# Attention B: the rounded high parts of the weights are written by transfers that GpSimd issues, in place of casts on VectorE

## The chip, the cores and the metric

The kernel is one program on 8 cores of one Trainium2 chip, with one launch. Each core computes half of the tokens of one of the four batches (two cores share a batch). The metric is the device time of the slowest core, in microseconds (us).

## What is computed

```python
x = x + attn_a(layernorm(x))      # 16 heads of 16, causal softmax
x = x + ffn(layernorm(x))         # ternary weights w1, w2, w3
x = x + attn_b(layernorm(x))      # the part that the change touches
x = x + ffn(layernorm(x))

# attn_b, 16 heads, DK = 64, DV = 128, tokens 512 x 256 per batch
queries, gates = split(tokens @ Wqg); keys, values = split(tokens @ Wkv)
queries, keys, values = l2norm(queries), l2norm(keys), l2norm(values)
attn = square(relu(1 - r * (1 - queries @ keys.T)))
out = tanh_norm(attn @ values) * tanh(silu(gates)) * exp(ls_hws)
return out @ Wo
```

## The kernel before, in words

Every matmul that takes float32 operands is done as three matmuls on rounded parts: an operand is split into a *high* part (rounded to fp32r, the format that TensorE multiplies at full speed) and a *low* part (the value less its high part, rounded in turn), and the products high·high, high·low and low·high are summed in PSUM (`split_product`, `project_out`).

The order of the work is written out by hand for each engine, with semaphores between them: each engine has one queue of instructions that it takes strictly in order. The stages are attention A (to about 86 us of the span), the first FFN (`ffn_pe(0)`, `ffn_dve(0)`), a LayerNorm and the selection of the core's own tokens, attention B, and the second FFN.

Attention B goes over 8 pairs of heads. In pass p of a loop from -1 to 8 the engines work on three pairs at once: similarities, squares and aggregates of pair p, projections and norms of pair p+1, and the output sums of pair p-1. The weights of a pair are one 128 x 1792 float32 block in DRAM, `wb[p]`: 1280 columns for keys, values and gates, 512 for the output. The query weights of two pairs are a 128 x 512 block `wq[p // 2]`.

How a pair's weights come in, before the change:
- SyncE (the queue SP) issues the transfers into `w_raw[p % 2]` and, for even p, `qw_raw` (L344, L351).
- VectorE rounds them with copies: `high_projections(p)` makes `w_hi` (128 x 1280) and for even p `qw_hi` (128 x 512), `high_out(p)` makes `wo_hi` (128 x 512). Those of pairs 0 and 1 stand in the first FFN, between its steps f = 2 and 4; those of pairs 2 to 7 in the loop: in pass p `high_out(p + 2)` between the two `gate_aggregate`, and `high_projections(p + 3)` as the last step.
- GpSimd (POOL) subtracts: `low_weights` makes `w_lo` in pieces of 512, 512 and 256 columns and `wo_lo`, `low_queries` makes `qw_lo`. Those of pairs 0 and 1 stand ahead of `ln_rstd_of(2)`, the inverse deviations of the LayerNorm behind the first FFN.

The small power functions that the loop needs are on POOL too, in the same queue: `ninv` (`output_norms`, pair p-1), `qinv` (`query_norms`), `kvinv` twice (`key_norms`, `value_norms`), and the low part `g_lo` of each head's gated output. VectorE waits for `ninv` between its first and its second square of a pass (`output_norm`), and for `qinv` behind the low parts of the keys (`queries_normalised`); TensorE transposes the normalised queries, and behind that stand its output product and its aggregates.

## Time and profile before

| | |
|---|---|
| median of 3 runs | 288.25 us (288.1 to 289.13) |
| device time of the profiled execution | 288.7 us |
| spans of its 8 cores | 281.9 to 286.6 us; core 6 is the longest |
| TensorE's granted clock, mean | 0.949 to 0.970 of full speed |
| transfers | 15.73 MB, all issued by SP but the instruction fetches |

The page shows one core; the rows of single instructions below are of core 6, whose span of 286.6 us is 2.1 us less than the device time. A time is counted from the first instruction of that core. The busy shares say how full an engine is over the whole span, not what the end waits for; that is read from the chain of work that ended last, and from the idle time in brackets ahead of an instruction.

### The profile page before, as it was taken

Reading aid. Unit: us, or ns where it says so; the run is one execution under the profiler, and the core shown is the slowest. Engines: PE = TensorE matmul, PEld = TensorE weight load, DVE = VectorE, ACT = ScalarE, POOL = GpSimd, SP = SyncE. Lnnn points to the kernel's source line nnn. Section 1 sums busy time; section 2 is a strip of 40 time slices with the busy share of each in tenths; the row PEclk is TensorE's granted clock in tenths of the full one; section 3 lists DMA queues with packets and bytes.
Section 4 is the critical chain, followed back from the end, with each engine's and each line's share of the span. In section 5 each row is a group of like instructions: output and inputs, shape, how many; then the busy total and the mean of one; then the engine's idle time right before and its main releaser. Section 6 shows DMA issues by size and latency. Waiting matters only on the chain.

```text
span 284.9 us, 4918 instructions; the slowest of 8 cores (281.9 to 286.6 us)
## 1 busy us (share of the span) xinstructions
PE 258.3 (91%) x1677; PEld 220.9 (78%) x1677; DVE 210.8 (74%) x512; ACT 162.5 (57%) x328; POOL 138.1 (48%) x150
## 2 busy tenths in 40 slices
PE   7799899999999978989997978989969989898895
PEld 6587586866687857878996977988959979797684
DVE  7698977877657897368699488597895895946553
ACT  8528268787642443378674591683843847665242
POOL 8442750005011289558674692855946829161300
PEclk9999869999999997999997995999969999999998
DMA  6928750000122234000022030040030000000001
GB/s 154 287 74 168 147 124 3 1 0 2 45 87 55 113 129 141 28 0 0 2 83 84 0 101 31 2 166 0 8 124 0 3 0 2 0 0 0 2 0 39
DMA packets 7400, 15.73 MB, mean 55 GB/s; under 512 B 1168, under 2 KB 4112, under 8 KB 7376
## 3 DMA queue, kind: packets, MB, share of 16 engines
q1 hardware_dynamic: 7376, 15.42, 18.6%
q8 instruction: 13, 0.21, 0.3%
q14 instruction: 11, 0.09, 0.1%
HBM read 12.80 MB, written 0.26 MB: 46 GB/s over the span
## 4 chain that ended last, share of the span: by engine, by line
PE 52%; DVE 22%; issue 10%; POOL 9%; ACT 3%; DMA 2%; SPq 1%; DVEq 0%; POOLq 0%; ACTq 0%
PE psum L1678 9%; PE psum L1246 6%; PE psum L1523 5%; PE psum L1277 4%; PE psum L1704 4%; PE psum L1358 3%; DVE attn L1070 3%; PE psum L1339 3%; DVE kst L1077 3%; PE psum L1380 3%; DMA U<-in_wqk 2%; PE psum L1536 2%; PE psum L1257 2%; DVE big_lo L1028 2%; POOL ninv L488 2%
## 5 line engine op out<-in xcount | busy, mean ns | idle before, releaser
L709 ACT ACTIVATE relu<-psum,bias,scale 128x256 f32<-128x256 f32 x64 | 31.8, 568 | 6.9 <-PE psum L1665 5.2
L445 POOL TENSOR_TENSOR w_lo<-w_raw,w_hi 128x512 fp32r<-128x512 f32 (+1 forms) x24 | 29.3, 1233 | 12.1 <-DVE w_hi L1010 12.1
L1678 PE MATMUL psum<-attn,vsb 128*128 128x256 f32 x128 | 34.5, 419 | 0.0
L909 DVE CUSTOM_DVE_ANT_0 xn<-psum,maskrow 128x512 f32<-128x512 f32 (+1 forms) x64 | 27.4, 487 | 6.3 <-PE psum L1339 5.8
L1070 DVE TENSOR_TENSOR attn<-relu 128x512 f32<-128x512 f32 x32 | 27.6, 869 | 4.3 <-ACT relu L709 4.1
L1678 PEld LDWEIGHTS psum<-attn,vsb 128*128 128x128 f32 x128 | 26.4, 216 | 3.6
L618 ACT ACTIVATE U<-psum 128x512 f32<-128x512 f32 (+1 forms) x48 | 22.0, 528 | 11.0 <-PE psum L1363 11.0
L480 POOL TENSOR_TENSOR kvinv<-kvss,expo 128x8 f32<-128x8 f32 x8 | 13.1, 1636 | 29.4 <-DVE kvss L1117 29.4
L495 POOL TENSOR_TENSOR g_lo<-gated,g_hi 128x256 fp32r<-128x256 f32 x16 | 12.9, 804 | 19.7 <-ACT g_hi L757 19.3
L1136 DVE TENSOR_TENSOR gated<-psum,gate 128x256 f32<-128x256 f32 x16 | 6.8, 424 | 19.0 <-ACT agg L751 19.0
L751 ACT ACTIVATE agg<-psum 128x256 f32<-128x256 f32 x16 | 6.1, 384 | 22.3 <-PE psum L1678 22.2
L1664 PE MATMUL psum<-q_hi,kst 128*128 128x256 f32 x64 | 17.0, 294 | 1.9 <-DVE q_lo L1170 1.4
L1358 PE MATMUL psum<-qs,ks 128*128 128x512 f32 (+1 forms) x64 | 18.1, 381 | 0.3 <-ACT U L618 0.3
L1339 PE MATMUL psum<-ks,qs 128*128 128x512 f32 (+1 forms) x64 | 16.7, 373 | 1.3 <-DVE mx L909 0.6
L1665 PE MATMUL psum<-q_lo,kst 128*128 128x256 f32 x64 | 16.1, 279 | 0.0
L1339 PEld LDWEIGHTS psum<-ks,qs 128*128 128x128 f32 x64 | 11.1, 208 | 5.8 <-issue 2.3
L1164 DVE SCALAR_TENSOR_TENSOR res<-psum,norm,res 128x256 f32<-128x256 f32 x32 | 14.0, 478 | 0.8 <-PE psum L1704 0.4
L1664 PEld LDWEIGHTS psum<-q_hi,kst 128*128 128x128 f32 x64 | 12.0, 188 | 3.1 <-DVE q_lo L1170 1.6
L688 ACT ACTIVATE fsig<-psum 128x512 f32<-128x512 f32 (+1 forms) x12 | 5.9, 491 | 14.3 <-PE psum L1523 14.3
L415 POOL TENSOR_SCALAR ks<-kpair,kmask,kones 128x512 fp32r<-128x512 f32 x12 | 9.5, 802 | 9.4 <-DMA qs<-U 9.4
L1704 PE MATMUL psum<-wo_hi,g_hi 128*128 128x256 f32 x32 | 11.8, 369 | 2.3 <-DVE res L1164 1.4
L474 POOL TENSOR_TENSOR qinv<-qss,expo 128x4 f32<-128x4 f32 x8 | 9.7, 1209 | 8.6 <-DVE qss L1086 8.4
(233 smaller groups left out, 801.5 us busy)
## 6 DMA issues: line engine op xcount, KB each, us to landing
w_raw<-in_wb SPq DMA_DIRECT2D x8, 896.0 KB, 5.0
ffn_raw<-in_w SPq DMA_DIRECT2D x3, 768.0 KB, 8.5
kpair<-U SPq DMA_DIRECT2D x9, 128.0 KB, 3.1
qs<-U SPq DMA_DIRECT2D x9, 128.0 KB, 3.5
qw_raw<-in_wq SPq DMA_DIRECT2D x4, 256.0 KB, 5.1
xres<-in_x SPq DMA_DIRECT2D x2, 256.0 KB, 3.1
U<-in_wqk SPq DMA_DIRECT2D x2, 256.0 KB, 6.1
U<-in_consts SPq DMA_DIRECT2D x2, 128.0 KB, 5.4
```

What stands on the lines that cost most here:

```text
L445: pool.tensor_tensor(w_lo[p % 2][:, at], w_raw[p % 2][:, at], w_hi[p % 2][:, at].bitcast(F32), ALU.subtract).then_inc(w_lo_set, 1)
L618: act.activation(PT[:, k % 2, g, 512 * j:512 * j + n], bank[P2_BANKS[j][0]][:, 0:n], ACT.Exp, scale=float(DH) ** -0.5).then_inc(p2_exp, 1)
L709: act.activation(relu[hh][:, j, :], bank[SIM_BANKS[j // 2]][:, (j % 2) * OWN:(j % 2 + 1) * OWN], ACT.Relu, bias=bias[p % 2][:, j, hh:hh + ...
L909: last = dve.tensor_tensor_reduce(masked[:, (3 * n + j) % 2, c:c + w], bank[to][:, c:c + w], maskrow[:, S - w:S], 1.0, -3.0e38, ALU.add, A ...
L1070: dve.tensor_tensor(attn[hh][:, 2 * i:2 * i + 2, :], r, r, ALU.mult).then_inc(attn_set, 1)
L1246: last = pe.matmul(to, left(k)[a], right(k)[b], start=(i == 0 and k == 0), stop=(i == 2 and k == KD - 1))
L1339: last = pe.matmul(to[:, c:c + (it + 1) * P], qs[:, n // PIECE, it * P:(it + 1) * P], ks[:, n, 0:(it + 1) * P], start=True, stop=True)
L1358: pe.matmul(to[:, c:c + w], ks[:, u, jt * P:(jt + 1) * P], qs[:, u // PIECE, jt * P:S], start=(c == 0), stop=False, skip_group_check=True)
L1664: pe.matmul(to, k_t[:, j * P:(j + 1) * P], q_hi[p % 2][:, hh, :], start=True, stop=False)
L1665: last = pe.matmul(to, k_t[:, j * P:(j + 1) * P], q_lo[p % 2][:, hh, :], start=False, stop=True)
L1678: last = pe.matmul(bank[AGG_BANKS[hh]][:, 0:OWN], vsb[p % 2][:, j, hh, :], attn[hh][:, j, :], start=(j == 0), stop=(j == TB - 1))
L1704: last = pe.matmul(to[:, t * DM:(t + 1) * DM], g[hh][:, tok], w[:, p % 3, hh, :], start=(i == 0), stop=(i == 2))
```

## The change

The high parts are no longer made by VectorE. GpSimd issues transfers from the same DRAM blocks straight into `w_hi`, `wo_hi` and `qw_hi`; source and destination have different types, and the values are rounded on the way. SP's transfers into `w_raw` and `qw_raw` stay, since the low parts are still made from them. So each weight is read from DRAM twice. Each transfer has a semaphore of its own, and POOL's subtractions wait for the raw and for the high block.

```diff
@@ SP
                 if p >= 2:
-                    sp.wait_ge(w_hi_set, 2 * (p - 1))
                     sp.wait_ge(w_lo_set, 4 * (p - 1))
@@ POOL
+            def load_high(p):
+                if p >= 2:
+                    pool.wait_ge(g_mm, p - 1)
+                    pool.wait_ge(kv_mm, 2 * (p - 1))
+                pool.dma_start(w_hi[p % 2][:, :], wb[p][:, 0:KD * PW]).then_inc(w_hi_in[p % 2], 16)
+
+            def load_high_out(p):
+                if p >= 3:
+                    pool.wait_ge(o_mm, 2 * (p - 2))
+                pool.dma_start(wo_hi[:, p % 3].rearrange("p h c -> p (h c)"), wb[p][:, KD * PW:]).then_inc(wo_hi_in[p % 2], 16)
+
+            def load_high_queries(p):
+                if p % 2 == 0:
+                    if p:
+                        pool.wait_ge(q_mm, p // 2)
+                    pool.dma_start(qw_hi[:, :], wq[p // 2]).then_inc(qw_hi_in, 16)
+
             def low_weights(p, first, n):
                 for c in range(first, first + n):
                     if c == first or c == 3:
-                        pool.wait_ge(w_hi_set, 2 * p + (2 if c == 3 else 1))
+                        pool.wait_ge(wb_in[p % 2], 16 * (p // 2 + 1))
+                        pool.wait_ge((wo_hi_in if c == 3 else w_hi_in)[p % 2], 16 * (p // 2 + 1))
...
+            pool.wait_ge(wq_set, 3)
+            load_high(0)
+            load_high_out(0)
+            load_high_queries(0)
+            load_high(1)
+            load_high_out(1)
             low_weights(0, 0, 4)
             low_queries(0)
             low_weights(1, 0, 4)
@@ POOL, in pass p
                 if cur:
                     gated_low(p, 1)
+                if ahead:
+                    load_high_out(p + 2)
+                if p + 3 < NPAIR:
+                    load_high(p + 3)
+                    load_high_queries(p + 3)
                 if p + 2 < NPAIR and p % 2:
                     query_norms(p + 2)
@@ VectorE: high_projections, high_out and their calls
-                dve.tensor_copy(w_hi[p % 2][:, :], w_raw[p % 2][:, 0:KD * PW]).then_inc(w_hi_set, 1)
-                    dve.tensor_copy(qw_hi[:, :], qw_raw[:, :]).then_inc(qw_hi_set, 1)
-                dve.tensor_copy(wo_hi[:, p % 3].rearrange("p h c -> p (h c)"), w_raw[p % 2][:, KD * PW:]).then_inc(w_hi_set, 1)
...
-                    if v == 0 and f in (2, 4):
-                        high_projections(f // 2 - 1)
-                        high_out(f // 2 - 1)
...
-                if cur and p + 2 < NPAIR:
-                    high_out(p + 2)
...
-                if p + 3 < NPAIR:
-                    high_projections(p + 3)
```

The first place is POOL's queue between the end of pass 1 and the middle of pass 2 (passes 3 and 4 read the same). This is before the change:

```order
L495 TENSOR_TENSOR g_lo<-gated,g_hi 128x256 [waits o_mm,g_hi_set]
L474 TENSOR_TENSOR qinv<-qss,expo 128x4 [waits qmax_set]
L488 TENSOR_TENSOR ninv<-nsq,expo 128x4 [waits nsq_set]
L448 TENSOR_TENSOR wo_lo<-w_raw,wo_hi 128x512 [waits w_hi_set]
L445 TENSOR_TENSOR w_lo<-w_raw,w_hi 128x512 [waits w_hi_set] x2
L455 TENSOR_TENSOR qw_lo<-qw_raw,qw_hi 128x512 [waits qw_hi_set]
```

and this is the same stretch in the changed kernel:

```order
L521 TENSOR_TENSOR g_lo<-gated,g_hi 128x256 [waits o_mm,g_hi_set]
L448 DMA wo_hi<-in_wb 128x512 [waits o_mm]
L443 DMA w_hi<-in_wb 128x1280 [waits kv_mm,g_mm]
L454 DMA qw_hi<-in_wq 128x512 [waits q_mm]
L500 TENSOR_TENSOR qinv<-qss,expo 128x4 [waits qmax_set]
L514 TENSOR_TENSOR ninv<-nsq,expo 128x4 [waits nsq_set]
L467 TENSOR_TENSOR wo_lo<-w_raw,wo_hi 128x512 [waits wo_hi_in1,wb_in1]
L464 TENSOR_TENSOR w_lo<-w_raw,w_hi 128x512 [waits w_hi_in0,wb_in0] x2
```

Three issues now stand between the last `g_lo` of a pass and the `qinv` and `ninv` behind it. At the end of an even pass there are two issues (no `qw_hi`) and `qinv` comes later, behind the first piece of `w_lo`:

```order
L448 DMA wo_hi<-in_wb 128x512 [waits o_mm]
L443 DMA w_hi<-in_wb 128x1280 [waits kv_mm,g_mm]
L514 TENSOR_TENSOR ninv<-nsq,expo 128x4 [waits nsq_set]
L467 TENSOR_TENSOR wo_lo<-w_raw,wo_hi 128x512 [waits wo_hi_in0,wb_in0]
L464 TENSOR_TENSOR w_lo<-w_raw,w_hi 128x512 [waits w_hi_in1,wb_in1]
L500 TENSOR_TENSOR qinv<-qss,expo 128x4 [waits qmax_set]
L464 TENSOR_TENSOR w_lo<-w_raw,w_hi 128x512 [waits w_hi_in1,wb_in1]
```

So there `ninv` moves behind two issues, and `qinv` moves behind two landings.

The second place is VectorE's queue at the end of pass 3, before the change:

```order
L1128 TENSOR_TENSOR scale<-kvinv 128x8
L1084 TENSOR_REDUCE qss<-qsq 128x4 [waits qpow_set,qsq_set]
L1086 TENSOR_SCALAR qss<-qss 128x4 [waits qred_set]
L1010 CAST w_hi<-w_raw 128x1280 [waits kv_mm,g_mm,wb_in0]
L1015 CAST qw_hi<-qw_raw 128x512 [waits q_mm,qw_in]
L1140 TENSOR_SCALAR nsq<-psum 128x4 [waits ss_mm]
```

and in the changed kernel:

```order
L1138 TENSOR_TENSOR scale<-kvinv 128x8
L1094 TENSOR_REDUCE qss<-qsq 128x4 [waits qpow_set,qsq_set]
L1096 TENSOR_SCALAR qss<-qss 128x4 [waits qred_set]
L1150 TENSOR_SCALAR nsq<-psum 128x4 [waits ss_mm]
```

The copies ahead of `nsq`, which `ninv` on POOL waits for, are gone, and the rest of VectorE's queue keeps its order.

## Rows read from the trace of the kernel before

**Rows 1.** The page, part 1: busy time, share of the span, instructions

```profile
PE 258.3 (91%) x1677; PEld 220.9 (78%) x1677; DVE 210.8 (74%) x512; ACT 162.5 (57%) x328; POOL 138.1 (48%) x150
```

**Rows 2.** Chain that ended last, core 6, in pass 5: start us, us, what

```profile
222.45 0.97 POOL ninv L488
...
224.78 1.25 POOL w_lo L445
...
227.20 1.01 POOL qinv L474
```

**Rows 3.** POOL in order of time, end of pass 3: start, us, instruction, [idle before]

```profile
201.58 0.76 POOL L495 TENSOR_TENSOR g_lo<-gated,g_hi 128x256 fp32r<-128x256 f32 x1
...
203.93 1.03 POOL L488 TENSOR_TENSOR ninv<-nsq,expo 128x4 f32<-128x4 f32 x1
...
206.18 2.97 POOL L445 TENSOR_TENSOR w_lo<-w_raw,w_hi 128x512 fp32r<-128x512 f32 x2
...
214.06 1.64 POOL L480 TENSOR_TENSOR kvinv<-kvss,expo 128x8 f32<-128x8 f32 x1 [3.68 <-DVE kvss L1117]
```

**Rows 4.** VectorE in order of time, the same stretch

```profile
202.28 0.81 DVE L1010 CAST w_hi<-w_raw 128x1280 fp32r<-128x1280 f32 x1
...
205.00 1.24 DVE L1146 TENSOR_TENSOR norm<-nsq,ninv 128x4 f32<-128x4 f32 x1 [0.90 <-POOL ninv L488]
```

**Rows 5.** POOL and VectorE in order of time, end of pass 4 and pass 5

```profile
221.16 1.29 POOL L495 TENSOR_TENSOR g_lo<-gated,g_hi 128x256 fp32r<-128x256 f32 x1
...
228.59 0.88 DVE L1092 TENSOR_TENSOR qinv<-qinv,head 128x4 f32<-128x4 f32 x1
```

**Rows 6.** Chain that ended last, core 6, in the first FFN

```profile
91.98 5.76 PE psum L1523 x24
97.73 0.96 PE psum L1536 x8
...
102.40 1.11 DVE big_lo L1028
```

**Rows 7.** First FFN, VectorE and TensorE in order of time

```profile
105.82 1.92 DVE L1010 CAST w_hi<-w_raw 128x1280 fp32r<-128x1280 f32 x1
...
102.71 0.61 PE L1523 MATMUL psum<-xT_lo,w12q 128*128 128x512 f32 x2
...
109.80 0.39 PE L1536 MATMUL psum<-w3q,big_hi 128*128 128x256 f32 x1 [2.24 <-DVE big_lo L1028]
...
113.36 3.16 PE L1257 MATMUL psum<-woa_hi 128*128 128x512 f32 x12
```

**Rows 8.** First FFN, POOL in order of time

```profile
100.10 3.99 POOL L445 TENSOR_TENSOR w_lo<-w_raw,w_hi 128x512 fp32r<-128x512 f32 x3 [11.34 <-DVE w_hi L1010]
...
107.82 4.20 POOL L445 TENSOR_TENSOR w_lo<-w_raw,w_hi 128x512 fp32r<-128x512 f32 x3 [0.76 <-DVE w_hi L1010]
111.98 1.27 POOL L448 TENSOR_TENSOR wo_lo<-w_raw,wo_hi 128x512 fp32r<-128x512 f32 x1
```

**Rows 9.** First FFN, SP's queue: issues in order of time

```profile
92.61 0.33 SPq L351 DMA_DIRECT2D qw_raw<-in_wq  x1
```

**Rows 10.** Transfers into w_raw (896 KB), then into qw_raw (256 KB): issue to landing

```profile
DMA to landing us min/median/max: 4.4/4.5/5.1
...
DMA to landing us min/median/max: 2.7/4.3/5.2
```

**Rows 11.** POOL in order of time, pass 0

```profile
129.57 1.64 POOL L484 TENSOR_TENSOR kvinv<-kvss,expo 128x8 f32<-128x8 f32 x1
...
136.76 1.26 POOL L455 TENSOR_TENSOR qw_lo<-qw_raw,qw_hi 128x512 fp32r<-128x512 f32 x1
139.92 1.64 POOL L480 TENSOR_TENSOR kvinv<-kvss,expo 128x8 f32<-128x8 f32 x1 [1.90 <-DVE kvss L1117]
```

**Rows 12.** TensorE in pass 4: the aggregates of its two heads

```profile
213.19 3.39 PE L1678 MATMUL psum<-attn,vsb 128*128 128x256 f32 x8
...
217.86 1.89 PE L1678 MATMUL psum<-attn,vsb 128*128 128x256 f32 x8
```

More of the change, by code:

```diff
@@ L204, in program @@
             "ls_exp", "r_set", "ident_set", "own_tr", "own_hi", "own_lo", "res_pick", "res_set"))
-        (w_hi_set, w_lo_set, qw_in, qw_hi_set, qw_lo_set) = (sem(n) for n in (
-            "w_hi_set", "w_lo_set", "qw_in", "qw_hi_set", "qw_lo_set"))
+        (w_lo_set, qw_in, qw_hi_in, qw_lo_set) = (sem(n) for n in (
+            "w_lo_set", "qw_in", "qw_hi_in", "qw_lo_set"))
+        w_hi_in = [sem(f"w_hi_in{i}") for i in range(2)]
+        wo_hi_in = [sem(f"wo_hi_in{i}") for i in range(2)]
         (k_mm, q_mm, kv_mm, g_mm, kss_mm, qt_mm, sim_mm, agg_mm, ss_mm, o_mm) = (sem(n) for n in (
@@ L346, in _ @@
                     if p:
-                        sp.wait_ge(qw_hi_set, p // 2)
                         sp.wait_ge(qw_lo_set, p // 2)
@@ L453, in low_queries @@
                 if p % 2 == 0:
-                    pool.wait_ge(qw_hi_set, p // 2 + 1)
+                    pool.wait_ge(qw_in, 16 * (p // 2 + 1))
+                    pool.wait_ge(qw_hi_in, 16 * (p // 2 + 1))
                     pool.tensor_tensor(qw_lo[:, :], qw_raw[:, :], qw_hi[:, :].bitcast(F32), ALU.subtract).then_inc(qw_lo_set, 1)
+            pool.wait_ge(wq_set, 3)
[4 more added lines that the diff above has]
+            load_high_out(1)
             low_weights(0, 0, 4)
@@ L1002, in _ @@
             dve.tensor_scalar(head[:, 2, :], head[:, 1, :], -1.0, 1.0, ALU.mult, ALU.add).then_inc(r_set, 1)
-            def high_projections(p):
-                dve.wait_ge(wb_in[p % 2], 16 * (p // 2 + 1))
-                if p >= 2:
-                    dve.wait_ge(g_mm, p - 1)
-                    dve.wait_ge(kv_mm, 2 * (p - 1))
-                dve.tensor_copy(w_hi[p % 2][:, :], w_raw[p % 2][:, 0:KD * PW]).then_inc(w_hi_set, 1)
-                if p % 2 == 0:
-                    dve.wait_ge(qw_in, 16 * (p // 2 + 1))
-                    if p:
-                        dve.wait_ge(q_mm, p // 2)
-                    dve.tensor_copy(qw_hi[:, :], qw_raw[:, :]).then_inc(qw_hi_set, 1)
-            def high_out(p):
-                if p >= 3:
-                    dve.wait_ge(o_mm, 2 * (p - 2))
-                dve.tensor_copy(wo_hi[:, p % 3].rearrange("p h c -> p (h c)"), w_raw[p % 2][:, KD * PW:]).then_inc(w_hi_set, 1)
             def ffn_dve(v):
```

## The prediction

> **What bounds the kernel now.** The page's busy shares come first [rows 1]: TensorE is busy for 91% of the span and VectorE for 74%, GpSimd (POOL) for 48%. That would say that POOL has room for more and VectorE gains from less. The chain of work that ended last says where that is too simple [rows 2]: attention B's passes take some 19 us each (`ninv` at 203.93 and at 222.45 [rows 2, 3]), and in pass 5 the chain goes `ninv`, a piece of `w_lo`, `qinv`, all on POOL. So the third view is POOL's own order of time around the end of a pass, with VectorE's beside it [rows 3, 4, 5]. The reader is to see two kinds of room there. Between the last `g_lo` of a pass and the last weight subtraction POOL has next to no idle time, and VectorE sits idle for 0.90 us until `ninv` is there. Behind the subtractions POOL idles for 3.68 us until `kvinv`. New work in the first place is late at once; in the second it would have been free. The issues of the changed kernel all stand in the first place.
>
> **What is removed.** In the first FFN five copies leave VectorE; the second of `w_hi` took 1.92 us [rows 7]. TensorE ended the up products of step f = 4 at 103.2 (the row at 102.71 and its second matmul), yet later it stood still for 2.24 us until `big_lo` came, and the stage's last output matmul ended at 113.36 [rows 7]. Without the copies TensorE need not wait. An output product of eight matmuls takes 0.96, the eight matmuls of an up product a third of 5.76, 1.92 [rows 6]. From 103.2 it has an output product, the last up product and two output products: 106.1 at the end of the up product, 108.0 at the end of all. The last `big_lo` stands three steps (`hid`, high part, low part) behind the up product; the low part took up to 1.11 [rows 6], and I take 0.75 for each, 108.4. The last output product then ends at 109.4, about 3.8 us earlier than 113.36 with a hop or two between engines. POOL sets a limit, since `ln_rstd_of(2)` is behind its subtractions. They began at 100.10 and ended at 113.25, with 0.76 us idle [rows 8], so they are 12.4 us of work. The high block of pair 0 can be there by about 98.1 (released at 92.6, when the ternary weights are set, as `qw_raw` was [rows 9]; one issue; 4.5 us to land as `w_raw` did [rows 10]), and POOL is free at 110.5. The statistics that it waits for can be there at 110.0, so 0.5 us of the gain goes. **First FFN: -3.3 us.**
>
> In the loop the copies of w_hi (0.81 us) and of `qw_hi` go from the end of a pass, that of `wo_hi` from its middle [rows 4]. They are worth what they let come earlier. `wo_hi` stood in time in which VectorE waits for TensorE anyway: nothing. The copy at the end held up `nsq` and, as I read the 1.29 us of a `g_lo` beside it against 0.76 us at the end of pass 3 [rows 3, 5], also POOL. I count both by taking `g_lo` at 0.76 below and by letting `nsq` be on time.
>
> **What is added: issues.** SP issues a transfer in 0.33 us [rows 9], but SP does nothing else and its issues are no work of GpSimd's. No row of this case has an issue by POOL. From below it costs SP's 0.33 us; from above 1.64 us, POOL's dearest small function in the loop (`kvinv`, [rows 3]). The nearest row is POOL's `qinv` on 4 columns, 1.01 us [rows 2]: software of the same engine on hardly any data. I take 1.0 us. For the landing I take 3.8 us from the end of an issue for `w_hi` (640 KB), between the shortest landing of 256 KB, 2.7 us, and the 4.5 us of 896 KB [rows 10].
>
> The Trainium skill, page "DMA: Bandwidth & Descriptors", section "Latency and other measured facts", puts the first byte of a transfer issued by GpSimd at about 1 us and that of one issued by SP at 0.6 us. If only this difference of 0.4 us were added to SP's issue, an issue would cost 0.73 us, and by that estimate the sum below would come to +4 us in place of +7.5. No run shown so far has such an issue.
>
> **The loop, pass by pass.**
> - *Even passes 2 and 4* (three issues, then `qinv`, then `ninv`). In pass 4: `g_lo` ends at 202.34 [rows 3]; three issues make it 205.3; `qinv` 1.01 and `ninv` 1.03 make it 207.4. Before, `ninv` ended at 204.96. VectorE waits for it in order, and behind it stand the second square, the low keys, the queries, and then TensorE's transposes. +2.4 us each, 4.8 us.
> - *Odd passes 1, 3 and 5* (two issues, then `ninv`; `qinv` behind the first `w_lo`). In pass 5: `g_lo` ends at 221.16 + 0.76 = 221.9 [rows 5]; two issues 223.9; landing 227.7; `w_lo` 1.25 and `qinv` 1.01 [rows 2] make it 230.0. VectorE took `qinv` at 228.59 [rows 5]: +1.4 us. By the other way, `ninv` ends at 224.9 in place of 223.4, +1.5 us. Both delays lie side by side, so I count 1.4 us three times, 4.2 us.
> - *Pass 0* (two issues behind `value_norms`, 131.21 [rows 11]). The issue of `w_hi` ends at 132.2, landed 136.0, two pieces of `w_lo` 2.97 [rows 3], `qw_lo` 1.26: 140.2, against 139.92 for `kvinv`. +0.3 us.
> - *Pass 6* has one issue ahead of `qinv`, which waited for VectorE before; half of it, +0.5 us.
>
> Sum of the loop: 4.8 + 4.2 + 0.3 + 0.5 = +9.8 us. The transfers themselves double the loop's weight traffic; each comes more than a pass ahead or as reckoned above, so I give them no further cost.
>
> **The clock.** In pass 4 the eight matmuls of head 0's aggregate took 3.39 us, those of head 1 1.89 us [rows 12]; the first come right behind TensorE's wait for the queries. That wait grows by the delays above, and a pass that ran the first set at full speed may now not. I add 1.0 us, less than one such loss of 1.5 us.
>
> **The sum.** -3.3 + 9.8 + 1.0 = +7.5 us. The profiled execution took 288.7 us, 0.45 us over the median; against the median 288.25 this gives **295.8 us**.
>
> **The rivals.**
> - *Cheap issues: not slower.* The place is the same, the end of each pass on POOL; the price is that of an issue. At 0.33 us the even passes lose 0.4 us each and the odd ones 0.1 (`qinv` is just in time), 1.1 us in all, and 288.25 + 1.1 - 3.3 gives 286.0 us. Between that and 9.8 us at 1.0 us an issue the loop loses about 13 us per us of issue, so the change breaks even at 0.50 us. For it: SP's own row. Against it: POOL's rows on hardly any data, 1.01 and 1.03 us [rows 2, 3]. 286 to 288 us.
> - *Middle: issues of 0.55 to 0.8 us.* 289 to 293 us.
> - *Dear issues, or slow landings.* At 1.64 us the even passes lose 4.3 us each, the odd ones 2.7, pass 0 2.6 and pass 6 1.1: 20.4 us, which with the FFN's gain is +17.1, and 306 us with the clock. A landing 2 us later than I take (the transfer converts, and `w_raw` and `wo_hi` run beside it) costs 2 us in passes 0, 1, 3 and 5, so 8 us more, 304 us. For it: rounding transfers have no row. Against: no landing of these blocks took over 5.2 us [rows 10]. 299 to 306 us.
> - *The FFN's gain is not had.* If the first high blocks come after 100 us, POOL ends its subtractions as late as before, `ln_rstd_of(2)` is no earlier, and 3.3 us are missing: 299 us. Five issues and 2 MB more on the queues speak for it; the 7 us between 92.6 and 100.1 speak against.
>
> **How the numbers follow.** Issues of about 1 us and landings as before (293 to 299 us, the FFN's failure at its upper edge): 0.48. Dear issues or slow landings: 0.22. Middle: 0.14. Cheap issues: 0.16. Leaving out the last tenth at each end gives 287 to 304 us; the likeliest case's own range is 293 to 299 us. A measurement of this kernel can tell some 0.5% from no change, 1.4 us. Below 286.8 us lies most of the cheap case, 0.13; within 286.8 to 289.7 us the rest of it and the edge of the middle, 0.08; slower 0.79.
>
> **What would show it.** An issue row on POOL of 0.9 to 1.2 us, five of them from 92.6 us and two or three at each pass's end. The first FFN ending near 110 us with TensorE not waiting 2.24 us. VectorE's wait for `ninv` growing from 0.9 us by 1.5 to 2.5 us in the even passes, and in odd passes a wait for `qinv` that was not there. POOL's wait ahead of `w_lo` ended by a transfer. Passes of some 21 us in place of 19. It would be wrong if POOL's queue went on while a transfer's descriptors are still made, if issues were under 0.5 us, or if VectorE, ahead by its copies, took up the delays in its own idle time.

## The result and the profile after

| | before | changed |
|---|---|---|
| median | 288.69 us (288.1 to 290.11, 4 runs) | 298.57 us (297.25 to 299.15, 4 runs) |
| ratio | | 1.0328, 95% interval 1.0275 to 1.0382 |
| profiled execution | 288.7 us | 298.33 us |
| spans of the cores | 281.9 to 286.6 us | 284.2 to 295.4 us |
| granted clock, share of full speed, mean of a core | 0.949 to 0.970 | 0.936 to 0.964 |

In some executions, whatever the kernel, the cores of one die or of both run at a lower granted clock and the time is longer; the times and ratios here and below leave those out.

The kernel is slower by 3.3%, about 9.5 us. The prediction was 295.8 us (287 to 304) with a chance of 0.79 for slower. The time is in the range, but the working behind it is only partly right: several terms missed, and their errors nearly cancel, which is luck.

The page of the changed kernel, core 6. First the busy shares, which answer to [rows 1]; then the queue of POOL's transfers; the shares of the chain that ended last; and the issues, with KB and the median us from issue to landing:

```profile
PE 260.7 (88%) x1677; PEld 223.4 (76%) x1677; DVE 193.4 (65%) x492; ACT 162.8 (55%) x328; POOL 146.7 (50%) x170
...
q0 software_dynamic: 2880, 8.39, 10.1%
...
PE 50%; DVE 14%; DMA 12%; POOL 11%; issue 8%; ACT 2%; SPq 1%; POOLq 0%; DVEq 0%
...
w_raw<-in_wb SPq DMA_DIRECT2D x8, 896.0 KB, 5.1
w_hi<-in_wb POOLq DMA_DIRECT2D x8, 640.0 KB, 5.3
...
wo_hi<-in_wb POOLq DMA_DIRECT2D x8, 256.0 KB, 3.3
```

VectorE does 20 instructions and 17 us less than in [rows 1], and the kernel is slower: its busy time was not what the end waited for. The shares of the chain before were these:

```profile
PE 52%; DVE 22%; issue 10%; POOL 9%; ACT 3%; DMA 2%; SPq 1%; DVEq 0%; POOLq 0%; ACTq 0%
```

What is new is that transfers make up 12% of the chain and not 2%. Most of that is two stretches, the first FFN and the odd passes.

**An odd pass.** POOL, then VectorE, in order of time (start, us, instruction, idle before it and its releaser), from the last `g_lo` of pass 4 on. They answer to [rows 2, 5]:

```profile
227.94 0.73 POOL L521 TENSOR_TENSOR g_lo<-gated,g_hi 128x256 fp32r<-128x256 f32 x1
228.62 0.62 POOL L448 DMA_DIRECT2D wo_hi<-in_wb  x1
229.24 0.54 POOL L443 DMA_DIRECT2D w_hi<-in_wb  x1
229.79 1.54 POOL L514 TENSOR_TENSOR ninv<-nsq,expo 128x4 f32<-128x4 f32 x1
232.52 1.29 POOL L467 TENSOR_TENSOR wo_lo<-w_raw,wo_hi 128x512 fp32r<-128x512 f32 x1 [1.19 <-DMA wo_hi<-in_wb]
235.51 1.27 POOL L464 TENSOR_TENSOR w_lo<-w_raw,w_hi 128x512 fp32r<-128x512 f32 x1 [1.71 <-DMA w_hi<-in_wb]
236.74 1.01 POOL L500 TENSOR_TENSOR qinv<-qss,expo 128x4 f32<-128x4 f32 x1
```

```profile
231.36 0.17 DVE L1156 TENSOR_TENSOR norm<-nsq,ninv 128x4 f32<-128x4 f32 x1 [0.93 <-POOL ninv L514]
...
233.86 1.41 DVE L1087 TENSOR_TENSOR kst<-psum,kst 64x512 fp32r<-64x512 f32 x2
237.78 1.22 DVE L1102 TENSOR_TENSOR qinv<-qinv,head 128x4 f32<-128x4 f32 x1 [2.51 <-POOL qinv L500]
```

An issue holds POOL for 0.54 to 0.62 us. POOL then waits 1.19 and 1.71 us for landings, and `qinv` stands behind that wait. From the start of `g_lo` to VectorE's `qinv` it is 9.84 us; before it was 7.43 (228.59 less 221.16 [rows 5]). The loss is 2.41 us. In passes 1 and 3 of this core it is 0.98 and 1.89 us.

The chain that ended last goes through the same place. The transfer's piece reaches from its issue to its landing:

```profile
229.24 6.14 DMA w_hi<-in_wb
...
236.74 1.02 POOL qinv L500
```

More is lost behind `qinv`. VectorE's multiplication with it takes 1.22 us beside POOL's next subtraction, where it took 0.88 [rows 5], and TensorE's rows behind it are slower too. Before, then after: the transposes of the queries, and the first aggregate.

```profile
230.34 0.63 PE L1645 MATMUL psum<-ident,qn 128*128 128x128 f32 x4 [0.68 <-DVE qn L1096]
...
232.11 1.89 PE L1678 MATMUL psum<-attn,vsb 128*128 128x256 f32 x8
```

```profile
239.87 1.09 PE L1650 MATMUL psum<-ident,qn 128*128 128x128 f32 x4 [3.39 <-DVE qn L1106]
...
242.27 2.38 PE L1683 MATMUL psum<-attn,vsb 128*128 128x256 f32 x8
```

TensorE's wait grew from 0.68 to 3.39 us, and from the transposes to the last `g_lo` of the pass its granted clock was 1.00 before and 0.82 after: 0.50 from 239.9 to 242.0 and 1.00 again from 245.0 on.

**An even pass.** POOL, then VectorE, from the last `g_lo` of pass 3 on, as in [rows 3, 4]:

```profile
208.06 0.74 POOL L521 TENSOR_TENSOR g_lo<-gated,g_hi 128x256 fp32r<-128x256 f32 x1
208.74 0.62 POOL L448 DMA_DIRECT2D wo_hi<-in_wb  x1
209.36 0.54 POOL L443 DMA_DIRECT2D w_hi<-in_wb  x1
209.88 0.55 POOL L454 DMA_DIRECT2D qw_hi<-in_wq  x1
210.42 1.05 POOL L500 TENSOR_TENSOR qinv<-qss,expo 128x4 f32<-128x4 f32 x1
211.43 1.02 POOL L514 TENSOR_TENSOR ninv<-nsq,expo 128x4 f32<-128x4 f32 x1
212.42 1.29 POOL L467 TENSOR_TENSOR wo_lo<-w_raw,wo_hi 128x512 fp32r<-128x512 f32 x1
213.87 2.89 POOL L464 TENSOR_TENSOR w_lo<-w_raw,w_hi 128x512 fp32r<-128x512 f32 x2 [0.16 <-DMA w_hi<-in_wb]
```

```profile
212.49 1.25 DVE L1156 TENSOR_TENSOR norm<-nsq,ninv 128x4 f32<-128x4 f32 x1 [1.94 <-POOL ninv L514]
...
213.74 0.68 DVE L1080 TENSOR_TENSOR attn<-relu 128x512 f32<-128x512 f32 x1
214.44 1.41 DVE L1087 TENSOR_TENSOR kst<-psum,kst 64x512 fp32r<-64x512 f32 x2
```

`ninv` ends 4.39 us behind the start of `g_lo`, before 3.38 [rows 3]: 1.0 us late, and VectorE's idle time ahead of `norm` grew from 0.90 us [rows 4] to 1.94. But behind the square `attn` the lateness is gone. The square and `kst` in the kernel before, VectorE:

```profile
206.24 1.78 DVE L1070 TENSOR_TENSOR attn<-relu 128x512 f32<-128x512 f32 x1
208.05 1.41 DVE L1077 TENSOR_TENSOR kst<-psum,kst 64x512 fp32r<-64x512 f32 x2
```

Before, the square `attn` took 1.78 us beside POOL's running subtractions; now it takes 0.68: it starts at 213.74, in POOL's gap of 0.16 us for a landing. From `g_lo` to `kst` it is 6.47 us before and 6.38 after. The gap gave VectorE back what the issues had taken.

**The first FFN.** POOL, VectorE and TensorE, which answer to [rows 7, 8]:

```profile
90.78 0.78 POOL L443 DMA_DIRECT2D w_hi<-in_wb  x1 [4.14 <-DVE w3q L924]
...
93.16 0.54 POOL L448 DMA_DIRECT2D wo_hi<-in_wb  x1
101.20 3.69 POOL L464 TENSOR_TENSOR w_lo<-w_raw,w_hi 128x512 fp32r<-128x512 f32 x3 [7.51 <-DMA w_hi<-in_wb]
...
111.44 1.25 POOL L467 TENSOR_TENSOR wo_lo<-w_raw,wo_hi 128x512 fp32r<-128x512 f32 x1
...
112.92 0.71 POOL L380 TENSOR_TENSOR rstd<-varied,expo 128x2 f32<-128x2 f32 x1
```

```profile
113.67 0.74 DVE L854 TENSOR_SCALAR xn<-xres,mv,rstd 128x256 f32<-128x256 f32 x2 [3.72 <-POOL rstd L380]
```

```profile
107.20 0.38 PE L1541 MATMUL psum<-w3q,big_hi 128*128 128x256 f32 x1 [0.48 <-DVE big_lo L1041]
...
108.25 2.91 PE L1262 MATMUL psum<-woa_hi 128*128 128x512 f32 x12
114.46 1.12 PE L1240 MATMUL psum<-ident,xn 128*128 128x128 f32 x4 [3.30 <-DVE xn L854]
```

TensorE's wait of 2.24 us [rows 7] is 0.48, and its last output matmul ends at 108.25 in place of 113.36 (this core reached the stage some 2 us earlier, so 3 us of that are the change's). But POOL's first block of `w_hi` lands only near 101 us, 10 us behind its issue, POOL ends its subtractions at 112.7, and `rstd` behind them keeps VectorE waiting for 3.72 us and then TensorE for 3.30, where TensorE did not wait before. What follows is slower as well. Two stretches shortly behind the stage, before and then after (stretch, its length, busy times of PE, PEld, DVE, ACT and POOL, the granted clock, share of the DMA engines, GB/s):

```profile
116.00:119.00 3.00, 2.91 (x25) 2.54 (x24) 2.31 (x4) 1.20 (x2) 3.00 (x2) 1.00 0.33 136
```

```profile
117.00:120.00 3.00, 3.00 (x16) 3.00 (x16) 0.69 (x1) 0.59 (x1) 2.06 (x2) 0.50 0.00 0
```

The granted clock is 0.50, the lower of the two levels (1.2 GHz), from the end of TensorE's wait at 114.4 to 120; before it was 1.00 (2.4 GHz) from 116 on, and low, 0.56, only from 110.0 to 113.4, behind the wait of 2.24 us. From `rstd` to the first `qinv` of attention B it is 11.78 us in place of 9.67, and in the median over the cores 11.17 in place of 9.68. The two cores in which TensorE waits for only 0.84 us there keep 9.69.

### The profile page after: what moved, and what is told of

It reads as the page before. It is cut to its first block, busy times and chain, and to the rows that moved or that the text cites. A ratio compares the mean times of both kernels' runs of the same rounds, so it can differ in the third digit from the quotient of the medians.

```text
span 295.4 us, 4938 instructions; the slowest of 8 cores (284.2 to 295.4 us)
## 1 busy us (share of the span) xinstructions
PE 260.7 (88%) x1677; PEld 223.4 (76%) x1677; DVE 193.4 (65%) x492; ACT 162.8 (55%) x328; POOL 146.7 (50%) x170
## 4 chain that ended last, share of the span: by engine, by line
PE 50%; DVE 14%; DMA 12%; POOL 11%; issue 8%; ACT 2%; SPq 1%; POOLq 0%; DVEq 0%
PE psum L1683 10%; PE psum L1251 8%; DMA w_hi<-in_wb 6%; PE psum L1282 4%; DMA wo_hi<-in_wb 4%; PE psum L1709 4%; PE psum L1363 3%; PE psum L1344 3%; PE psum L1385 2%; DVE qinv L1102 2%; DMA U<-in_wqk 2%; PE psum L1528 2%; POOL qinv L500 2%; DVE xn L940 1%; DVE kst L1087 1%
## 5 line engine op out<-in xcount | busy, mean ns | idle before, releaser
L464 POOL TENSOR_TENSOR w_lo<-w_raw,w_hi 128x512 fp32r<-128x512 f32 (+1 forms) x24 | 27.2, 1145 | 14.9 <-DMA w_hi<-in_wb 14.8
L1080 DVE TENSOR_TENSOR attn<-relu 128x512 f32<-128x512 f32 x32 | 22.8, 714 | 9.4 <-ACT relu L740 9.3
L521 POOL TENSOR_TENSOR g_lo<-gated,g_hi 128x256 fp32r<-128x256 f32 x16 | 11.7, 730 | 19.6 <-ACT g_hi L788 18.9
L1363 PE MATMUL psum<-qs,ks 128*128 128x512 f32 (+1 forms) x64 | 17.3, 369 | 0.3 <-ACT U L649 0.3
L1344 PE MATMUL psum<-ks,qs 128*128 128x512 f32 (+1 forms) x64 | 16.1, 366 | 1.4 <-DVE mx L940 1.0
L1670 PE MATMUL psum<-q_lo,kst 128*128 128x256 f32 x64 | 16.8, 288 | 0.0
L1650 PE MATMUL psum<-ident,qn 128*128 128x128 f32 x32 | 6.0, 320 | 12.0 <-DVE qn L1106 11.9
L1344 PEld LDWEIGHTS psum<-ks,qs 128*128 128x128 f32 x64 | 10.5, 196 | 6.0 <-issue 2.7
```

The costliest lines, as they stand in the source:

```text
L464: pool.tensor_tensor(w_lo[p % 2][:, at], w_raw[p % 2][:, at], w_hi[p % 2][:, at].bitcast(F32), ALU.subtract).then_inc(w_lo_set, 1)
L1080: dve.tensor_tensor(attn[hh][:, 2 * i:2 * i + 2, :], r, r, ALU.mult).then_inc(attn_set, 1)
L1344: last = pe.matmul(to[:, c:c + (it + 1) * P], qs[:, n // PIECE, it * P:(it + 1) * P], ks[:, n, 0:(it + 1) * P], start=True, stop=True)
L1363: pe.matmul(to[:, c:c + w], ks[:, u, jt * P:(jt + 1) * P], qs[:, u // PIECE, jt * P:S], start=(c == 0), stop=False, skip_group_check=True)
L1670: last = pe.matmul(to, k_t[:, j * P:(j + 1) * P], q_lo[p % 2][:, hh, :], start=False, stop=True)
```

## Experiments

The ratios are against runs of the kernel before on the same chip, with their 95% interval. The medians of "before" were 287.4 to 288.6 us in these groups of runs.

**1. The loop alone.** The first FFN's copies stay on VectorE.

```diff
@@ VectorE, first FFN
+                    if v == 0 and f in (2, 4):
+                        cast_high(f // 2 - 1)
@@ POOL, ahead of the subtractions
-            load_high(0)
-            load_high_out(0)
-            load_high_queries(0)
-            load_high(1)
-            load_high_out(1)
```

> The first FFN keeps its five copies on VectorE; only the loop's 15 rounding transfers are left (pairs 2 to 7). Theory A (all of the loss is in the loop, the first FFN gave nothing): in the profile of the changed kernel POOL's rstd behind the first FFN comes 1.2 us earlier than before, but the ternary weights were set 1.8 us earlier too, so the stage is even 0.6 us longer. Then this kernel is at +9 to +10 us against before, 297.5 to 298.5 us, about as the changed kernel. Rival (the prediction's own terms: first FFN -3.3, loop some +13): +12 to +13 us, 301 us.

Measured: 296.5 us (two runs), ratio 1.0287 (1.0231 to 1.0344), +8.3 us. That is nearer theory A than the rival: the loop alone carries most of the 9.5 us.

**2. The first FFN alone.** Five transfers there, the loop's copies on VectorE.

> The other part alone: pairs 0 and 1 come by the five rounding transfers in the first FFN, the loop's high parts stay casts on VectorE. Theory A: 0 to +1 us against before (288.5 to 289.5 us): POOL waits until 101 us for the first high block, since 3.2 MB are on the queues at once, and its subtractions end as late as before. Rival (the prediction): -3.3 us, 285 us.

Measured: 289.6 us, ratio 1.0043 (1.0013 to 1.0072). The gain of 3.3 us is not had, and a little is lost, 1.2 us, which with the 8.3 of experiment 1 makes the 9.5. In core 6 a `w_hi` took 9.1 to 11.4 us to land. The cores differ: in four of them POOL starts its subtractions at 94.4 to 96.6 us and the stage takes 19.9 to 20.7 us, in the other four it starts at 100.3 to 101.6 and the stage takes 21.9 to 23.1, where before it was 21.7 to 22.2 in all. So the gain is there in the cores whose first block lands early, and the slowest core is not one of them.

**3. The loop's issues alone.** The kernel before, with 15 extra rounding transfers at the changed kernel's places, into spare tiles.

```diff
+                if ahead:
+                    spare_load(1, wb[p + 2][:, KD * PW:])
+                if p + 3 < NPAIR:
+                    spare_load(0, wb[p + 3][:, 0:KD * PW])
+                    if (p + 3) % 2 == 0:
+                        spare_load(2, wq[(p + 3) // 2])
```

> The kernel before with all its casts, and besides the loop's 15 transfers issued by POOL at the places of the changed kernel, of the same size and with rounding, but into spare tiles that nobody reads; POOL waits only for a spare tile's own transfer of the pass before, long landed. It prices issue and traffic without a wait for a landing. Theory A1 (half issue, half landing): 15 issues at 0.57 us, 1.15 us in each odd and 1.7 us in each even pass ahead of ninv, +6 to +7 us against before. Rival A2 (the wait for landings is nearly all of it): +1 to +3 us.

Measured: 307.4 us (two runs), ratio 1.0665 (1.06 to 1.073), +19 us. Both theories missed by far. Two of the eight cores had a granted clock of 0.855 in the profiled execution; experiment 4 shows the same loss with no core under 0.92. Core 3, POOL and then VectorE, at the end of a pass:

```profile
166.87 1.04 POOL L476 TENSOR_TENSOR qinv<-qss,expo 128x4 f32<-128x4 f32 x1
167.89 1.00 POOL L490 TENSOR_TENSOR ninv<-nsq,expo 128x4 f32<-128x4 f32 x1
168.87 1.27 POOL L450 TENSOR_TENSOR wo_lo<-w_raw,wo_hi 128x512 fp32r<-128x512 f32 x1
170.12 2.47 POOL L447 TENSOR_TENSOR w_lo<-w_raw,w_hi 128x512 fp32r<-128x512 f32 x2
```

```profile
168.93 3.69 DVE L1164 TENSOR_TENSOR norm<-nsq,ninv 128x4 f32<-128x4 f32 x1 [2.25 <-POOL ninv L490]
```

`norm` multiplies 4 columns and takes 0.15 to 0.17 us where POOL stands still. Here it ends with the third of POOL's subtractions. VectorE's instruction with two operands in SBUF got in nowhere between them. In the kernel before the same instruction waits for one subtraction, 1.24 us [rows 4]. An estimate from these rows: 15 issues of 0.68 us are 10 us, and eight `norm` of 2057 ns in the mean (core 3) in place of 978 are 8.6 us. That would make the whole loss, if all of it lies on the path, which was not shown.

**4. The same with nothing rounded.** The spare tiles are plain float32.

> The kernel before with the same 15 extra transfers issued by POOL at the same places as in the run before it (the loop's casts stay on VectorE, the spare tiles are read by nobody), but into spare tiles of plain float32, so that nothing is rounded on the way. Theory: the loss came from the place of the issues and from VectorE's operations with two operands in SBUF that wait out POOL's back-to-back work; rounding is no part of it. Then issues stay at 0.54 to 0.78 us and the time at 304 to 308 us. Rival: the rounding makes the transfer dear (descriptors, conversion). Then an issue is cheaper or the landing of 640 KB shorter than 5 us, and the time is under 300 us.

Measured: 307.1 us, one run, so without an interval. An issue takes 0.67 us in the mean over the cores, against 0.68 in experiment 3, and 640 KB land in 4.9 us in the median against 5.2 with rounding. Rounding is some 0.3 us of the landing, and not the cause.

**5. Pair 1 behind pair 0 in the first FFN**, on SP's queue and on POOL's, so that pair 0 lands alone.

```diff
             load_high_queries(0)
+            low_weights(0, 0, 1)
             load_high(1)
             load_high_out(1)
-            low_weights(0, 0, 4)
+            low_weights(0, 1, 3)
```

> The changed kernel with one difference in the first FFN: pair 1's transfers are held back until pair 0's high block has landed (SP's w_raw of pair 1 waits for it, POOL issues pair 1's two behind its first piece of w_lo). Theory B (transfers share the queues, so the first block lands only at 101 us): w_hi of pair 0 lands by 97 us, POOL's subtractions end 3 us earlier, rstd comes 2 to 3 us earlier, 295.5 to 296.5 us. Rival (the total of 3.2 MB sets the end whatever the order, pair 1's blocks then are what POOL waits for): within 1 us of the changed kernel, 298 to 299 us.

Measured: 298.4 us, ratio 1.0341 (1.0281 to 1.0401): no change in the whole. The first `w_hi` did land early (POOL's subtractions start at 95.6 to 98.4 us over the cores, in place of 97.1 to 102.0), yet in core 2 VectorE and then TensorE show where the gain went:

```profile
97.10 5.80 DVE L1042 TENSOR_TENSOR big_lo<-hid,big_hi 128x512 fp32r<-128x512 f32 x1
```

```profile
102.95 0.58 PE L1542 MATMUL psum<-w3q,big_hi 128*128 128x256 f32 x1 [3.77 <-DVE big_lo L1042]
```

`big_lo` takes 0.69 us alone. Beside POOL's unbroken work from 95.56 to 102.3 us it took 5.80, on the FFN's own path. In seven of the eight cores one `big_lo` took 3.2 to 5.9 us. In core 6 the longest took 1.84, and from the FFN's start to the `rstd` behind it it took 19.93 us, where the median over the cores is 22.93 in the changed kernel and 22.18 here. So the forecast gain is had in one core of eight, by how the two engines' work happens to meet.

**6. Landings early, issues where they are.** A third `w_hi` buffer and a fourth `wo_hi` let each transfer start a pass earlier.

```diff
-                    load_high_out(p + 2)
+                    load_high_out(p + 3)
-                    load_high(p + 3)
+                    load_high(p + 4)
```

> The changed kernel with a third w_hi buffer and a fourth wo_hi, so that the loop's w_hi and wo_hi are issued one pass earlier, at the same places of POOL's queue and in the same number (pair 2's stand behind the first FFN's subtractions). POOL then never waits for a landing of them in the loop. Theory C (the price of the issue is paid through collisions: VectorE's operations with two SBUF inputs wait for all the work that POOL has back to back, and the landing waits were gaps through which VectorE slipped): no faster than the changed kernel, 298 to 303 us, with norm taking 2.4 us or more where it takes 0.15 alone. Rival (the wait for landings is the loss of the odd passes, 2.4 us each, 1.0 us of it over the issues): 3 to 5 us under the changed kernel, 293 to 295 us.

Measured: 302.7 and 306.7 us in two runs, too few for an interval; in the second the granted clock was 0.86 to 0.88 in six of the eight cores. So it is slower than the changed kernel by at least 4 us, and the rival is refuted. With the landing waits gone POOL works without a break. Core 7, VectorE; POOL's subtractions run from 215.44 to 220.40:

```profile
215.50 4.92 DVE L1164 TENSOR_TENSOR norm<-nsq,ninv 128x4 f32<-128x4 f32 x1 [1.96 <-POOL ninv L521]
```

The mean of the eight `norm` is 2072 ns here (1625 to 2073 over the cores); it is 978 before and 298 to 434 in the changed kernel. POOL's waits for landings cost it time and are gaps in which VectorE's instructions get through; taking them away alone makes it worse.

**7. Issues in POOL's idle time.** A third `w_hi` buffer; `w_hi` and `qw_hi` are issued ahead of `key_norms` and `wo_hi` behind it, where POOL idled for 3.68 us [rows 3].

```diff
+                if p + 3 < NPAIR:
+                    load_high(p + 3)
+                    load_high_queries(p + 3)
                 if nxt:
                     key_norms(p + 1)
+                if ahead:
+                    load_high_out(p + 2)
...
-                if ahead:
-                    load_high_out(p + 2)
-                if p + 3 < NPAIR:
-                    load_high(p + 3)
-                    load_high_queries(p + 3)
```

> The changed kernel with a third w_hi buffer, and with the loop's issues moved into POOL's idle stretches: w_hi and qw_hi ahead of key_norms, wo_hi behind it. The first FFN is that of the changed kernel. Theory D (the place at the end of a pass, ahead of ninv, is what the loop pays for; elsewhere issues and landings are hidden): the loop's loss of 8 to 9 us goes, 289 to 291 us, VectorE's wait for ninv back at 0.9 us. Rival (the transfers cost by themselves, by their traffic or by holding SBUF): 295 us or more.

Measured: 290.12 us, ratio 1.0058 (1.0024 to 1.0091). The same 15 transfers in another place of the same queue: by the two ratios 7.8 us of the loss are gone.

**8. The same, with the first FFN's copies on VectorE.**

> As the kernel with issues in POOL's idle stretches, and the first FFN as before, with its five casts on VectorE. Theory D: 287 to 289 us, level with before or up to 0.5% under it: only the loop's copies, about 1 us a pass, are off VectorE, and they stood partly in idle time. Rival: as above, 295 us or more. The difference to the kernel with transfers in the first FFN prices that part again: 0 to 1 us by the part alone.

Measured: 288.59 us, ratio 0.9989 (0.9962 to 1.0016): level with the kernel before. The loop by transfers then costs nothing and brings nothing; the 0.6% of experiment 7 are the first FFN's.

**9. and 10. Which passes carry the loss.** As 7, but only the issues ahead of the odd passes are moved, or only those ahead of pass 0 and of the even passes. The diff is of the first (the issues of the iterations with even p stand ahead of an odd pass); in its mirror image 0 and 1 change places.

```diff
-                if p + 3 < NPAIR:
+                if p % 2 == 0 and p + 3 < NPAIR:
                     load_high(p + 3)
...
+                if p % 2 == 1 and p + 3 < NPAIR:
+                    load_high(p + 3)
```

> The changed kernel with a third w_hi buffer, in which only the issues that stood ahead of the odd passes 1, 3 and 5 (two each) are moved ahead of key_norms and behind it, into POOL's idle stretch; those ahead of the even passes 2 and 4 (three issues, then qinv and ninv) stay at the end of the pass. The version with both moved took 290.1 us, the changed kernel 298.6: 8.5 us to share out. Theory, from the traces: the odd passes carry most of it (VectorE takes qinv 2.4 us later than before, ninv of the even passes is only 1.0 us late), so this gives 291.5 to 293.5 us. Rival, the shares of the prediction (4.8 us for the even passes, 4.2 for the odd ones): 294 to 296 us.

> The mirror image: the issues that stood ahead of pass 0 and of the even passes 2 and 4 are moved into POOL's idle stretch, those ahead of the odd passes stay at the end of the pass, with the third w_hi buffer here too. Theory (the odd passes carry most of the loss): 295.5 to 297.5 us. Rival, the shares of the prediction: 293 to 295 us. If both runs end above what their shares add up to, the two places are not independent, since a landing wait or an issue in one pass shifts what stands beside it in the next.

Measured: odd passes freed 289.71 us, ratio 1.0069 (1.0032 to 1.0106); even passes freed 296.5 us, ratio 1.0297 (1.0225 to 1.037). The first is level with experiment 7, the second with the changed kernel. The theory had the right side and was too mild: the odd passes carry not most of it but all that can be measured.

**11. and 12. Pair 0 earlier still.** As 7, with `w_hi` of pair 0 in the third buffer, issued in attention A's tail.

```diff
+            pool.wait_ge(m_tr, PIECES)
+            pool.dma_start(w_hi[2][:, :], wb[0][:, 0:KD * PW]).then_inc(w_hi_in[0], 16)
             ln_rstd_of(1)
```

> As the kernel with issues in POOL's idle stretches, and the high block of pair 0 goes into the third buffer, already during the tail of attention A. Theory B (the first FFN's gain is lost to the late first landing): POOL starts its subtractions at about 92 us in place of 101, pair 1's block has landed when they reach it, the rstd behind the first FFN comes 3 us earlier: 285 to 287 us, faster than both kernels. Rival (a busier POOL holds up big_lo in VectorE in its place, or the traffic does): within 1 us of the kernel without the early block.

> The version with w_hi of pair 0 loaded in attention A's tail and with the loop's issues in POOL's idle stretches, timed once more, since its first interval (0.9916 to 1.0021) did not tell it from the kernel before. If the 1.8 us that the first feed-forward stage gained are real in the whole, the ratio is 0.992 to 0.997; the rival is that they are given back and the ratio is 0.998 to 1.002.

Measured: 287.7 us, ratio 0.9969 (0.9916 to 1.0021), and again 287.9 us, ratio 0.9968 (0.9941 to 0.9994). The first forecast, 285 to 287 us, was missed. POOL, core 1 of the second:

```profile
91.92 0.56 POOL L451 DMA_DIRECT2D wo_hi<-in_wb  x1
92.46 3.72 POOL L467 TENSOR_TENSOR w_lo<-w_raw,w_hi 128x512 fp32r<-128x512 f32 x3
...
103.67 1.29 POOL L470 TENSOR_TENSOR wo_lo<-w_raw,wo_hi 128x512 fp32r<-128x512 f32 x1
108.66 0.19 POOL L379 TENSOR_TENSOR varied<-mv,eps 128x2 f32<-128x2 f32 x1 [3.69 <-DVE mv L845]
```

POOL is done at 105.0 and waits 3.69 us for the statistics, where in the changed kernel they waited for POOL. The stage gained 2.0 us (below), of which 0.9 us (0.32% of 288.7) stand in the whole: the only version ahead of the kernel before, at the edge of what was measured.

## Why the prediction came out as it did

Two tables, worked out from the starts of rows of each core's trace, medians over the eight cores, in us. First the stages: from the first up product of the first FFN to the `rstd` behind it; from there to `ninv` of pass 1; from there to the last `ninv`.

```
                        FFN      to ninv(1)   to last ninv
before                  21.94    32.73        119.12
changed                 22.93    34.96        123.25
loop alone (1)          22.16    33.52        126.18
FFN alone (2)           21.30    33.07        118.74
issues idle-time (7)    21.29    32.38        120.71
pair 0 early (12)       19.94    32.39        120.86
```

Then the time of each pass, from the last `g_lo` of the pass ahead to its own. So the issues ahead of a pass, its wait for `ninv` and its wait for `qinv` count to that pass. The last row is of cores 0 to 3 alone, whose granted clock was the higher one.

```
pass              1        2        3        4        5        6
before            18.53    19.83    17.92    19.89    17.92    15.81
changed           20.37    19.80    19.88    19.52    20.42    15.09
idle-time (7)     19.23    20.03    17.91    20.07    17.90    16.38
odd freed (9)     18.99    19.90    17.86    19.98    17.86    15.10
even freed (10)   19.65    19.55    20.06    19.86    19.90    16.27
```

The odd passes grew by 1.8, 2.0 and 2.5 us, 6.3 in all, and the even ones not at all. With the odd passes freed (9) they are back within 0.5 us; with the even ones freed (10) they are not. In core 6, which sets the time, the odd passes grew by 7.6 us.

- **The place of the loss: right.** The issues stand at the end of a pass, ahead of `ninv` and `qinv`. The same transfers in POOL's idle time cost nothing (8), as the first part said of the two kinds of room.
- **The first FFN, -3.3 us: wrong.** The stage changed by +1.0 us, and the stretch behind it, to the first `qinv`, by +1.5 (9.68 to 11.17), with the lower clock behind TensorE's wait; no term had that. The copies did hold up TensorE, whose part got 3 us shorter in core 6. The step that failed is "the high block of pair 0 can be there by about 98.1 us". The landing was taken as 4.5 us, and was 10: five high blocks, the raw block of pair 1 and the raw query weights, 3.2 MB, are issued within some 3 us. That their sharing is the reason is argued, and experiments 5 and 12 agree with it: sent ahead, the first block lets POOL start earlier. The rival "the FFN's gain is not had" gave this condition, POOL's first high block after 100 us, and the row is at 101.20. Its chance was folded into the upper edge of the main case, where it should have stood on its own. Experiment 5 adds what no part of the prediction had: with POOL early, its unbroken work can hold up `big_lo`.
- **An issue, 1.0 us: too dear.** It is 0.54 to 0.62 us, once 0.78, between the bounds but nearer SP's 0.33 [rows 9] than the 1.01 of a small function on POOL. The choice "by the nearest row of the same engine" was the wrong one.
- **The landing of `w_hi`, 3.8 us from the end of the issue: too cheap.** In pass 5 it was 5.6 us (229.78 to 235.38), in pass 3 of the same core 5.1 and in pass 1 4.4. `w_hi` stands behind a `wo_hi` of 256 KB on the same queue, and the price was taken from transfers that had theirs alone; that this is the reason was not shown. Rounding is some 0.3 us of it (4).
- **Odd passes, +1.4 us each: right in place, short of a part.** In pass 5 of core 6 issues 0.84 us less and landing 1.8 us more than taken give 2.36 us, for 2.41 measured. But that is one pass of one core. In the medians over the cores it is 1.15, 0.75 and 1.22 us late in passes 1, 3 and 5, less than the 1.4 forecast. The step that missed is that a pass loses what its `qinv` is late. Behind it 0.35 us more go between VectorE's `qinv` and the transposes, and 0.25 to 0.6 behind the transposes. The passes lost 6.3 us for 4.2; moving their issues away gave 7.5 us in the time of the slowest core (the ratio from 1.0328 to 1.0069, of 288.7 us).
- **Even passes, +2.4 us each: wrong.** `ninv` is 1.0 us late, as the same working gives with issues of 0.57 us. But the step "VectorE waits for it in order, and behind it stand ..." took the lateness for lost. It was made up two instructions later, as shown above. "VectorE takes up the delays" stood among the things that would prove the forecast wrong, though by the freed copies; what did it was that a square of 1.78 us became one of 0.68.
- **"I give them no further cost":** true of the transfers among themselves in the loop, but the step looked at engines one by one. Moving work on POOL moves the times at which VectorE's two-operand instructions get through, up or down: by the estimate above 8.6 of the 19 us in experiment 3, and in experiment 6 enough to turn a saved wait into a loss of 4 us.
- **The clock, +1.0 us: right in the loop.** The aggregates' mean went from 412 to 417 ns over 128 matmuls in core 6, 0.6 us, and by 8 ns in the medians over the cores, 1.0 us. The first aggregate of passes 3 and 5, at full speed before (1.89 us), took 2.47 and 2.53 in the median, as the prediction feared, and that of pass 4 went from 3.26 to 2.79. What it did not reckon is the 1.5 us of the clock behind the first FFN.
- **The estimate from the Trainium skill**, page "DMA: Bandwidth & Descriptors", section "Latency and other measured facts": an issue of 0.73 us and a sum of +4 us. The issue, 0.54 to 0.62 us, was nearer that than the 1.0 us taken, and the sum was not, because landings and the FFN went the other way.
- **A slip in the rival of dear issues:** with issues of 1.64 us its own working makes pass 0 lose some 1.0 us and not 2.6. Nothing of the forecast hangs on it.

So +7.5 forecast against some +9.5 measured hides larger errors. By the medians over the cores the first FFN with the stretch behind it came out 5.8 us worse than forecast (+1.0 and +1.5 for -3.3), and the loop, clock included, 5.9 us better (0.7 and 4.1, and nothing behind it, for 10.8). These medians add up to +7.3 us; the time itself is that of the slowest core, whose span grew by 8.8. With the measured issue of 0.57 us in place of 1.0, and 13 us of loop per us of issue, the prediction would have said 295.8 - 5.6 = 290.2 us; two other errors kept it near the result. Experiment 1 has 1.4 us less in the loop's first part than the changed kernel, since TensorE does not wait there ahead of it, and 2.9 us more in the second: its aggregates take 439 ns in the median over the cores for 417, which over 128 matmuls is as much. Why the clock was lower there stays open.

## What to carry to other kernels

An issue on an in-order engine costs its time where it stands, and the wait for its landing costs whatever is queued behind: put issues where the queue idles, a buffer further ahead, before asking whether transfers beat copies. A block that is issued together with others can land much later than alone (640 KB: 10 us with 3.2 MB on the way, 4 to 6 in the loop), so price a landing from a crowded stretch of the trace. A delay can cost more than its own length: look at the clock that is granted behind it. Where VectorE and GpSimd both read SBUF, price a change of one on the other's instructions too; a gap in GpSimd's work may be worth more than it costs.

## What the runs showed of the hardware

- **VectorE's instruction with two operands in SBUF waits out a run of GpSimd's.** The same `norm` on 128x4 took 0.17 us with POOL idle, 1.25 beside one subtraction, 2.50 and 3.69 beside two and three, 4.92 beside a run that lasted as long; `big_lo` 0.69 and 5.80. The Trainium skill, page "SBUF — State Buffer", section "Who interferes with whom", says that such an instruction contends with a GpSimd instruction that reads SBUF. The traces agree, and show more than one such instruction waited for. Why VectorE gets in after one subtraction in the kernel before and in version 7 (978 ns in the mean in both), and after several where issues stand right ahead and no landing wait follows (3, 6), was not settled. An issue alone does not hold it: in pass 4 a square took 0.69 us beside one (209.86).
- **It is not confined to two operands.** In the changed kernel's pass 5 `qss`, one operand of 4 columns, took 1.26 us beside POOL's `wo_lo`, and 0.17 in pass 4.
- **An issue by GpSimd** of a transfer into 128 partitions took 0.54 to 0.78 us in the changed kernel, with a mean of 0.58 for `w_hi` (640 KB) and 0.60 for `wo_hi` (256 KB), and of 0.68 and 0.67 in experiments 3 and 4, rounding or not. SP's took 0.33 [rows 9].
- **Landings**: 640 KB from 4.3 to 12.4 us after their issue in core 6, 5.3 in the median; the two over 7 us are those of the first FFN.
- **The clock behind a wait of TensorE.** Behind waits of 3.30 us (first FFN) and 3.39 us (pass 5) the granted clock was 0.50 at first, and 1.00 in the matching stretches of the kernel before, where TensorE had waited for 0.68 us in pass 5 and not at all behind the first FFN.
